# One pool of eight PSUM banks in place of two of four, in a transformer tower on one core

**Profiler page.** One profiled execution on the slowest core, in us unless ns is written; L12 is line 12 of the kernel. 1 busy time (PEld: TensorE's weight loads), 2 busy tenths in 40 slices (PEclk: granted clock), 3 DMA queues, 4 the chain that ended last, 5 costly groups with the idle time before them and its releaser, 6 DMA issues.

```text
span 1193.9 us, 37826 instructions
## 1 busy us (share of the span) xinstructions
PE 1135.8 (95%) x12728; PEld 886.6 (74%) x12728; DVE 957.7 (80%) x2335; ACT 962.2 (81%) x1843; POOL 904.4 (76%) x1613
## 2 busy tenths in 40 slices
PE   6788999999999999999999999999999999999888
PEld 6676777777777777777777777777777777776556
DVE  3555788888888888888888888898888888888785
ACT  2345788888888888888888888888888888888785
POOL 4845898888788888878778878888878888786364
PEclk9889999999999999999999999999999999999999
DMA  8524334443434444444434444444443544322110
GB/s 223 152 61 113 104 100 109 130 114 95 121 100 121 116 120 113 117 112 113 123 86 123 122 110 102 114 113 106 115 122 96 130 115 115 91 76 70 41 45 30
DMA packets 205042, 127.61 MB, mean 107 GB/s; under 512 B 58257, under 2 KB 204246, under 8 KB 204758
## 3 DMA queue, kind: packets, MB, share of 16 engines
q1 hardware_dynamic: 202928, 123.63, 39.7%
q10 hardware_dynamic: 1926, 1.58, 0.5%
HBM read 64.92 MB, written 10.64 MB: 63 GB/s over the span
## 4 chain that ended last, share of the span: by engine, by line
PE 83%; ACT 6%; DVE 4%; issue 3%; DMA 2%; POOL 1%; SPq 1%; POOLq 0%; ACTq 0%; DVEq 0%
PE turn L566 16%; PE score L628 14%; PE turn L650 10%; PE turn L679 7%; PE turn L596 7%; PE score L608 7%; ACT prob L789 5%; PE turn L637 5%; PE turn L658 4%; PE turn L697 3%; PE turn L659 2%; DVE nmax L973 2%; PE turn L548 2%; PE turn L576 2%; PE turn L687 2%
## 5 line engine op out<-in xcount | busy, mean ns | idle before, releaser
L973 DVE TENSOR_REDUCE nmax<-score 99x8 f32<-99x1584 f32 x192 | 347.3, 1809 | 143.3 <-PE score L608 143.1
L789 ACT ACTIVATE prob<-score 99x1584 f32<-99x1584 f32 x192 | 286.5, 1492 | 76.8 <-PE score L628 76.1
L566 PE MATMUL turn<-wlin,xp 128*128 128x192 f32 x1188 | 218.6, 336 | 8.9 <-DMA xp<-in_x 8.5
L566 PEld LDWEIGHTS turn<-wlin,xp 128*128 128x128 f32 x1188 | 198.8, 197 | 10.1 <-issue 9.6
L628 PE MATMUL score<-qkT 32*99 32x198 f32 x3072 | 179.9, 348 | 8.2 <-DVE nmax L973 8.1
L1168 POOL TENSOR_TENSOR yg<-early,gout 128x512 f32<-128x512 f32 x99 | 126.2, 1274 | 41.9 <-DVE early L1033 39.3
L628 PEld LDWEIGHTS score<-qkT 32*99 32x99 f32 x3072 | 116.5, 161 | 51.2 <-issue 42.0
L596 PE MATMUL turn<-xT,wqkv 96*128 96x128 f32 x1188 | 153.6, 279 | 0.0
L650 PE MATMUL turn<-prob,vaug 99*32 99x198 f32 x3072 | 151.3, 337 | 0.0
L596 PEld LDWEIGHTS turn<-xT,wqkv 96*128 96x128 f32 x1188 | 140.5, 192 | 8.5 <-issue 8.5
L650 PEld LDWEIGHTS turn<-prob,vaug 99*32 99x32 f32 x3072 | 90.1, 110 | 63.2 <-issue 39.8
(11 more groups left out here) (98 smaller groups left out, 2286.4 us busy)
## 6 DMA issues: line engine op xcount, KB each, us to landing
xp<-in_x SPq DMA_DIRECT2D x63, 588.0 KB, 5.0
qkT<-qkd SPq DMA_DIRECT2D x168, 96.0 KB, 2.3
orec<-rden_kept SPq DMA_DIRECT2D x192, 49.5 KB
out<-h SPq DMA_DIRECT2D x99, 96.0 KB, 1.9
tab<-joined SPq DMA_DIRECT2D x98, 96.0 KB, 2.5
onum<-osb SPq DMA_DIRECT2D x64, 99.0 KB, 2.5
vaug<-vt SPq DMA_DIRECT2D x30, 148.5 KB
onum<-osb SPq DMA_DIRECT2D x64, 49.5 KB, 2.1
```

Source lines behind the costliest of these rows:

```text
L566: last = pe.matmul(turn[:, k, 0:D], xp[:, c, place:place + TILE], wlin[:, c, :], start=(c == 0), stop=(c == KC - 1))
L789: act.activation(prob[:, :, 4 * g:4 * g + 4, :].rearrange("p t r n -> p r t n"), score[0:TT, :, 0:2 * TOKENS].rearrange("p r (t n) -> p r ...
L973: dve.tensor_reduce(nmax[:, b % 2, :, g:HEADS:GROUPS].rearrange("p t r -> p r t"), score[0:TT, :, 0:2 * TOKENS].rearrange("p r (t n) -> p ...
```

**Timings so far.**

| what | value |
|---|---|
| median of three runs | 1190.12 us (1187.98 to 1194.17) |
| the profiled execution: its time, its span | 1195.66 us, 1193.9 us |
| TensorE matmul busy | 1135.8 us, 95% |
| VectorE, ScalarE, GpSimd busy | 957.7, 962.2, 904.4 us |
| TensorE busy, 0 to 60 us | 43.29 us |
| TensorE busy, 300 to 600 us | 295.77 us of 300 |
| TensorE busy, 1130 to 1194 us | 52.95 us of 64 |
| granted TensorE clock, mean | 0.989 |

**Reference program.**

```python
h = tok(x, W_lin, b_lin, cls_token)            # patches of 768 values -> 192
h = concatenate([cls_tok, h], axis=1)          # (64, 198, 192)
h = h + attn(layernorm(h), w_qkv, w_proj, b_proj)
h = h + ffn(layernorm(h), w_in, g_in, w_out, g_out)

def attn(x, w_qkv, w_proj, b_proj):            # 12 heads of 16
    q, k, v = heads(x @ w_qkv.T)
    q, k = rope(q * scale), rope(k)
    a = softmax(q @ k.T)
    return merge(a @ v) @ w_proj.T + b_proj

def ffn(x, w_in, g_in, w_out, g_out):          # 192 -> 2 x 512 -> 192
    up, gate = split(bitlinear(x, w_in, g_in))
    return bitlinear(silu(gate) * up, w_out, g_out)
# bitlinear: rmsnorm, inputs rounded to 8 bits by the row, weights to -1, 0, 1
```

**Modification.** The tensor `score` is gone and `turn` has all eight banks. The two score products call `take` as the others do, for four neighbouring banks. `take` looks at every place where as many neighbours as are asked for fit, and takes the one whose newest last use is oldest (at a tie, the smallest sum of last uses). It waits once for each bank that it takes. The readers find the banks by `bank_of`.

```diff
--- before.py
+++ after.py
@@ -36,6 +36,7 @@
 EPS_Q = 1e-5
 MAGIC = 12582912.0
 BANK = 512
+BANKS = 8
 
 KEEP = 4
 LATE = 1
@@ -268,8 +269,7 @@
         yi = sb("yi", [128, 2, FF], BF16)
         yiT = sb("yiT", [128, 2, FC, TILE], BF16)
 
-        score = pb("score", [128, 4, BANK])
-        turn = pb("turn", [128, 4, BANK])
+        turn = pb("turn", [128, BANKS, BANK])
         turnb = turn[:, :, :].bitcast(BF16)
 
         loaded_embed = sem("loaded_embed")
@@ -513,12 +513,12 @@
 
         @block.tensor
         def _(pe):
-            last_turn = [0] * 4
-            freed_by = [None] * 4
+            last_turn = [0] * BANKS
+            freed_by = [None] * BANKS
 
             def take(use, size, freed, count):
 
-                k = min(range(5 - size), key=lambda n: (max(last_turn[n:n + size]), sum(last_turn[n:n + size])))
+                k = min(range(BANKS + 1 - size), key=lambda n: (max(last_turn[n:n + size]), sum(last_turn[n:n + size])))
                 for n in range(k, k + size):
                     if freed_by[n] is not None:
                         pe.wait_ge(*freed_by[n])
@@ -526,13 +526,6 @@
                     last_turn[n] = len(bank_of) + 1
                 bank_of[use] = k
                 return k
-
-            def take_score(freed, count):
-                if score_freed[0] is not None:
-                    pe.wait_ge(*score_freed[0])
-                score_freed[0] = (freed, count)
-
-            score_freed = [None]
 
             def weight_sums():
                 pe.wait_ge(setup_dve, 3)
@@ -600,12 +593,12 @@
             def max_scores(n):
                 b, g = divmod(n, GROUPS)
                 pe.wait_ge(qkT_rounded, Q_COPIES[final_tile(b)])
-                take_score(max_done, n + 1)
+                k = take(("max", n), 4, max_done, n + 1)
                 place = TOKENS * b % QRING
                 for t in range(2):
                     for r in range(4):
                         rows = slice(32 * r, 32 * r + 31)
-                        last = pe.matmul(score[0:TT, r, t * TOKENS:(t + 1) * TOKENS],
+                        last = pe.matmul(turn[0:TT, k + r, t * TOKENS:(t + 1) * TOKENS],
                                          qkTr[rows, g, place + t * TT:place + (t + 1) * TT],
                                          qkTr[rows, GROUPS + g, place:place + TOKENS], start=True, stop=True)
                 last.then_inc(maxin_ready, 1)
@@ -620,12 +613,12 @@
             def exp_scores(n):
                 b, g = divmod(n, GROUPS)
                 pe.wait_ge(nmax_placed[b % 2], 16 * (b // 2 + 1))
-                take_score(exp_done, n + 1)
+                k = take(("exp", n), 4, exp_done, n + 1)
                 place = TOKENS * b % QRING
                 for t in range(2):
                     for r in range(4):
                         rows = slice(32 * r, 32 * r + 32)
-                        last = pe.matmul(score[0:TT, r, t * TOKENS:(t + 1) * TOKENS],
+                        last = pe.matmul(turn[0:TT, k + r, t * TOKENS:(t + 1) * TOKENS],
                                          qkT[rows, GROUPS + g, place + t * TT:place + (t + 1) * TT],
                                          qkT[rows, g, place:place + TOKENS], start=True, stop=True)
                 last.then_inc(st_ready, 1)
@@ -787,7 +780,7 @@
                 if b >= 1:
                     act.wait_ge(pv_ready, n - GROUPS + 1)
                 act.activation(prob[:, :, 4 * g:4 * g + 4, :].rearrange("p t r n -> p r t n"),
-                               score[0:TT, :, 0:2 * TOKENS].rearrange("p r (t n) -> p r t n", t=2), ACT.Exp,
+                               turn[0:TT, bank_of["exp", n]:bank_of["exp", n] + 4, 0:2 * TOKENS].rearrange("p r (t n) -> p r t n", t=2), ACT.Exp,
                                scale=DH ** -0.5).then_inc(exp_done, 1)
 
             def copy_v(i):
@@ -971,7 +964,7 @@
                 if b >= 2:
                     dve.wait_ge(nmaxT_ready, b - 1)
                 dve.tensor_reduce(nmax[:, b % 2, :, g:HEADS:GROUPS].rearrange("p t r -> p r t"),
-                                  score[0:TT, :, 0:2 * TOKENS].rearrange("p r (t n) -> p r t n", t=2),
+                                  turn[0:TT, bank_of["max", n]:bank_of["max", n] + 4, 0:2 * TOKENS].rearrange("p r (t n) -> p r t n", t=2),
                                   AX.X, ALU.max, negate=True).then_inc(max_done, 1)
 
             def invert(b):
```

**Forecast.** TensorE was taken to bound the kernel, busy for 295.77 of 300 us. The sum was 1190 - 0 (old waits) + 6 (feed-forward) - 5 (start and end) = 1191 us, range 1184 to 1204.

**Outcome.** The edit cost 2.8% of the run time.

The kernel after takes 1223.09 us, the median of four runs (1222.18 to 1227.03), against 1190.42 us for the kernel before (1187.98 to 1194.17) on the same chip. The ratio is 1.0285, with a 95% interval of 1.025 to 1.0319: slower by 2.9%, some 33 us, and outside the predicted range. Ratios here compare all runs of the two kernels; the two medians alone divide to 1.0274.

A forecast was written before the change was run, and what follows sets the result against it.

The forecast's parts named there:

- the term for the added bank waits: Each score use on TensorE has four bank waits for one, about 1,150 more; counted as nothing.
- The way to slower that was named: Ahead of the maximum scores' weight loads: a fifth of 1,150 x 0.10 us exposed, 1213 us; slower by over 0.5%: 0.27.
- The banks that scores take: Score windows keep at least one bank of the last scores, so the 20.9 us of waits stay; nothing won.
- the two old waits: TensorE's score-bank waits: 14.8 us (maximum scores behind the exponential) and 6.1 us (exponent scores behind the row maximum).
- a shifted window's other banks: Maximum scores also wait for an embedding, transpose or values bank; the latest release, the bias add, ends 0.54 us before.
- The feed-forward's pair and the bank of queries and keys: Feed-forward's pair may wait 1.26 us for queries and keys' copies, only in steps without one score use: 5 times, 6 us.
- Start and end: At the kernel's start and end, more banks may give back a few us; 5 us taken off in the sum.

**Why the prediction was wrong.**

The forecast was 1191 us, no change, in a range of 1184 to 1204; the kernel took 1223.09 us.

**The main cause.** The kernel after waits once for each of a score use's four banks. By the allocator's own rule, 223 of the 384 score uses wait four times for the same release; of the 192 maximum-score uses 58 do, and most others name the exponential's release one to three times beside releases that came earlier. That puts one more semaphore instruction on TensorE's queue for each use, 383 in all, and for the maximum scores it runs behind the release that ends last, the end of the exponential: the matmuls start 246 ns behind it (median) where it was 135 ns. 180 of the 192 uses wait last for an exponential; at 0.111 us each that is 20 us, and the idle time ahead of all 192 grew by 22.1 us (22.4 to 44.5). With the two old pools kept and only the score wait written four times, the kernel took 1214.0 us (ratio 1.0215); with the joined pool and its equal waits merged it took 1194.7 us (1.0049). The Trainium skill (Perfetto Trace Analysis, Identifying Dependency Chains) says that extra semaphore instructions may be put ahead of one that waits for several engines; the trace agrees, with 37,826 instructions before and 38,209 after, and adds that it happens for one semaphore named several times: with the two old pools and the same wait written four times the count is 38,209 as well.

**The step that failed** is the term for the added bank waits, about 1,150 of them, which the forecast put at nothing because "values, with four or five waits, have no idle time ahead of them on TensorE". It measured about 2.15%, or 23 us. The row on the values was read rightly (0.0 us idle before and after), and carried over wrongly. There TensorE is still at work on what came before while its queue goes through the waits; that none of the values' waits ends last is read from this idle time and was not tested apart. In the kernel before with two long-met waits put ahead of the score wait, 383 added instructions cost nothing either (ratio 0.9987, 0.9964 to 1.0011). There the added instruction runs ahead of the one that holds the score wait. At the maximum scores the bank wait is the last to end in 181 of 192 uses, and what comes behind it is paid in full. The profile before held the warning: the exponential as the releaser of 14.8 us of waits, 43 times, and 39.0 us of "issue" ahead of the same matmuls' weight loads. The other uses were as tight: from 100 to 1100 us, 169 of 170 started exactly 135 ns behind the exponential's release, a gap too short for the list of waits.

**The way to slower that was named** was that part of the added waits is exposed at the maximum scores. This was the cause, with a time of 1213 us, and it was given too little weight. Its price was built from other terms: a fifth of 1,150 waits at 0.10 us. The runs show 0.111 us for each instruction and not for each wait (the wait written twice, 383 more waits in the same instructions: ratio 0.9995, 0.9975 to 1.0015), exposed at nearly all of 192 maximum-score uses and at few of the exponent scores, whose idle time went from 8.2 to 9.9 us.

**The banks that scores take.** That the window keeps at least one bank of the scores before it, so that nothing of the two old waits is won, held: 14.8 and 6.1 us before, 18.7 and 7.4 us after. At most 1.8% was to be had from them, and nothing came. That a shifted window's other banks cost nothing held but once: at 647.38 us of the kernel after, the maximum scores waited 0.8 us for the bias add, where the forecast had seen 0.54 us to spare.

**The feed-forward's pair and the bank of queries and keys.** The size came out by luck, as the reason was wrong. The forecast counted 5 cases in which the feed-forward's input waits for the copies of queries and keys, 6 us, only in steps that lack a score use; the profile shows 6 such late starts and 5.9 us, all in full steps. The claim that every window leaves a free pair in a full step was wrong: it left out the window on banks 1 to 4 with queries and keys in bank 6. The late starts were also followed by lost clock (below), which the forecast did not count. Windows that begin at even banks leave a pair in each step: that and the merged waits together took 1186.68 us, ratio 0.997 (0.9951 to 0.999).

**Start and end** were to give 5 us back. With the waits merged and the windows at even banks, the joined pool wins 0.1 to 0.5%, so a gain of up to this size exists, but no run shows where.

**The clock.** The profiled run of the kernel after has a mean granted clock of 0.983 against 0.989, and TensorE is busy 5.7 us longer (1141.5 against 1135.8 us). The loss follows the feed-forward's late starts. In the kernel before no stretch from 86 to 1096 us is at the lower level, 1.2 GHz. In the kernel after there are five between 340 and 970 us, 23.9 us in all. They begin at 346.0, 496.2, 741.9, 892.1 and 963.8 us, each 1.1 to 1.7 us behind one of the six late starts (344.46, 494.50, 740.80, 890.74 and 962.55 us), ahead of which TensorE had been idle for 0.95 to 1.03 us. The sixth, at 569.15 us after 0.88 us idle, was followed by none. Columns: stretch, us, busy times of the engines, granted clock (PEclk), DMA share, GB/s; the first row is of the kernel before, the others are of the kernel after:

```profile
86.00:1096.00 1010.00, 988.49 (x11461) 769.30 (x11460) 846.66 (x2060) 864.81 (x1649) 811.41 (x1434) 1.00 0.42 110
346.00:349.40 3.40, 3.40 (x41) 1.87 (x33) 2.36 (x8) 1.59 (x5) 1.65 (x2) 0.50 0.02 5
496.20:506.40 10.20, 10.20 (x68) 8.32 (x61) 6.62 (x17) 5.66 (x13) 4.29 (x10) 0.50 0.46 128
```

The repeated waits alone did not bring this about: with the two old pools and the score wait written four times, TensorE was idle for as long ahead of the maximum scores, had no late feed-forward, and ran at full clock from 63 to 1127 us (mean 0.994 in the profiled run, 0.986 to 0.990 in the other three). Nor does a late start always do it: with the joined pool and merged waits, one of six was followed by such a stretch in the profiled run. What decides between them stays open. The clock is the smaller part of the 33 us: two runs of the kernel after at 0.987 took 1222.18 and 1222.53 us, and two of the kernel before at 0.987, in the runs beside the experiments, 1193.16 and 1193.45 us, which are still 29 us apart.

The account by ratios: 2.15% for the repeated waits (measured in the two old pools), 0.5% for the joined pool with its six late starts (measured with merged waits), 2.85% for both. The remaining 0.2% is inside the intervals. By medians the same three are 22.8, 3.5 and 32.7 us, and 6.4 us are left over, in which the clock behind the late starts may have a part; no run shows it apart.

**What to carry to other kernels.**

Ask of each wait whether it is the one that ends last; there, what stands between the release and the first matmul is on the path, and one semaphore instruction more is 0.11 us each time. A helper that hands out several buffers should wait once for each semaphore, at the highest count, and not once for each buffer. When pools are joined, walk through the places with the allocator's own rule, as an argument by hand missed one case that came six times; and look at the page's number of instructions, where the 383 were to be seen.

The Trainium skill (Perfetto Trace Analysis, Optimization Strategy) says that the same gap repeating on the engine that should be saturated can mean too few buffers. Here the gap ahead of the maximum scores repeated in nearly every step, and eight banks in one pool did not close it: 22.4 us in all before, 22.0 us with the joined pool, merged waits and even windows. The banks were eight in all in both kernels, so this speaks of sharing them and not of more of them.

**What the runs showed of the hardware that was not expected.**

- Two waits in one semaphore instruction cost TensorE the same as one: the start is 135 to 136 ns behind the release with the wait written once or twice, and 246 ns with four.
- Semaphore instructions follow one another at 0.111 us on TensorE's queue when they come behind a release, each shown as 51 ns long. Ahead of it, 383 of them cost nothing that can be measured.
- There is a third level, and it goes with the place of the late wait. With the joined pool and merged waits, 65 maximum-score uses start 90 or 91 ns behind the exponential's release. In all of them the semaphore instruction names another release first and the exponential second; its record begins ahead of the exponential's release and ends 33 to 35 ns behind it. Where the exponential is named first or alone, the record begins 28 or 29 ns behind the release, and the start is 135 or 136 ns behind it. Whether the kernel before would gain from the other order was not tried.
- A pause of TensorE of about 1 us in full work was followed by a stretch at 1.2 GHz in five of six cases in one profile (the kernel after) and in one of six in another (the joined pool with merged waits).
